# Front of a fused spectral and attention block: square roots and GpSimd powers in place of Ln and Exp, dummy matmuls between TensorE steps, a zeroed tile for the first ones, and a new order of the programs

### Which function is being tuned?

```python
def spectral(x):                      # theta, phi: 128 x 128
    real = x @ cos(theta + theta_noise)
    imag = x @ sin(phi + phi_noise)
    return sqrt(real * real + imag * imag)

x = x + 0.5 * spectral(layernorm(x))
y = layernorm(x)                      # eps 1e-5
n = layernorm(y) * g1 + b1            # 16 heads of 8, rope, causal window of 128 keys
h = y + attention(n) @ wo
x = x + h + ffn(layernorm(h) * g2 + b2)   # silu(n2 @ w1) * (n2 @ w3) @ w2, hidden 352
x = x + 0.5 * spectral(layernorm(x))
```

### What does the change do?

In the front the magnitudes take a Sqrt with scale 0.25 (which is half of the root), and the factor of the norms of x and of yn is a power of -0.5 on GpSimd; eps is put into the variance as a third group of the statistics. For yn the eps of both norms is folded: the variance gets eps + eps^2/(1 + eps), and g1 is scaled by (1 + eps)^-0.5. The norm of y stays Ln and Exp on ScalarE. ScalarE now loads four tables behind the sines' in place of three: sqrt, natural log and exp, silu, sqrt. The mask of the first group is made later in GpSimd's program. The first dummy matmuls read a tile that VectorE zeroes and are eight in place of five; a new step, fill, puts 17 dummy matmuls of 256 columns between TensorE's steps up to the first scores. The orders of all four engines' programs change, up to the end.

```diff
-EPS_GROUPS = (2, 3)
+EPS_IN_VAR = (EPS, EPS * EPS / (1.0 + EPS), EPS, EPS)
...
+            def x_power(k):
+                pool.wait_ge(x_mv[0], k + 1)
+                if k == 0:
+                    pool.wait_ge(consts_dve, 2)
+                n = width(k) // P
+                g.tensor_tensor(rstd[:, 0, rows(k)], mv[:, 0, rows(k), 1], const_col[:, 1:1 + n], ALU.pow).then_inc(x_rstd[0], 1)
+
+            def yn_power(k):
+                pool.wait_ge(x1_mv, k + 1)
+                n = width(k) // P
+                g.tensor_tensor(rstd[:, 2, rows(k)], mv[:, 1, rows(k), 1], const_col[:, 1:1 + n], ALU.pow).then_inc(yn_rstd, 1)
+
+            def scaled_g1():
+                pool.wait_ge(qkv_in, 16)
+                g.tensor_scalar(g1_scaled[:], g1, (1.0 + EPS) ** -0.5, None, ALU.mult).then_inc(g1_ready, 1)
...
+            x_power(0)
+            x_power(1)
+            x_power(2)
+            scaled_g1()
+            corner_masks()
+            yn_power(0)
             power(1)
             power(2)
+            yn_power(1)
+            ones_columns()
+            yn_power(2)
+            norm1(2)
+            rope_both()
             residual_input(0)
-            ones_columns()
-            norm1(2)
...
-            def mag_ln(k):
+            def magnitude(k):
                 act.wait_ge(*((z_ready[0], 1) if k == 0 else (z_pool, k)))
                 m = mag[:, 0, rows(k)]
-                activation(m, m, ACT.Ln, bias=const_col[:, 1:2]).then_inc(ln_z[0], 1)
...
+                activation(m, m, ACT.Sqrt, scale=0.25).then_inc(mag_ready[0], 1)
...
             turned_x(0)
             sines()
-            act.preload_act_table_set("natural_log_exp_and_others")
-            act.wait_ge(consts_dve, 5)
+            table("sqrt_and_others")
             square()
             turned_x(1)
             centred_weights()
-            x_ln(0)
-            mag_ln(0)
-            x_exp(0)
-            mag_exp(0)
+            magnitude(0)
             turned_x(2)
             square(1)
-            x_ln(1)
-            x_ln(2)
-            x_exp(1)
-            yn_ln(0)
-            mag_ln(1)
-            yn_exp(0)
-            mag_exp(1)
             square(2)
+            magnitude(1)
+            normedT(0)
+            magnitude(2)
+            table("natural_log_exp_and_others")
             y_ln(0)
-            normedT(0)
+            normedT(1)
+            y_ln(1)
             y_exp(0)
...
             x_stats_(0)
             x_stats_(1)
+            x_stats_(2)
             power()
-            x_stats_(2)
             x1_(0)
             x1_stats_(0)
             norm1(0)
             x1_(1)
             x1_stats_(1)
+            x1_(2)
             norm1(1)
             rotate(0, 0)
             rotate(0, 1)
             rope_first(0)
-            x1_(2)
+            x1_stats_(2)
...
             def keep_warm(n, bank):
-                pe.wait_ge(idents_made, 2)
+                pe.wait_ge(warm_made, 1)
...
+            def fill(n):
+                pe.wait_ge(xT_out[0], len(UNITS))
+                for _ in range(n):
+                    mm(TURN_BANK[:, 0:2 * P].rearrange("p (b n) -> p b n", b=2), warm[:, :], warm[:].unsqueeze(1).to_broadcast([P, 2, P]),
+                       start=True, stop=True)
...
-            keep_warm(5, OUT_BANK)
+            keep_warm(8, OUT_BANK)
...
             spectral(2)
             mask(0, 1)
+            fill(4)
+            fill(4)
+            normedT(0)
             mask(0, 0)
+            project(0, 0)
+            mask(0, 3)
             mask(0, 2)
-            normedT(0)
-            mask(0, 3)
-            project(0, 0)
             project(0, 1)
             normedT(1)
+            fill(4)
+            fill(3)
+            project(1, 1)
+            project(1, 0)
             values(0)
-            mask(1, 0)
+            score(0)
             values(1)
-            project(1, 0)
-            project(1, 1)
-            score(0)
+            fill(2)
             shift(0, 0)
             normedT(2)
...
```

More of the change, by code:

```diff
@@ L80, in build @@
         ident_b = sb("ident_b", [P, P], BF16)
+        warm = sb("warm", [P, P], BF16)
         ident_r = sb("ident_r", [P, P], FP32R)
@@ L84, in build @@
         first_mask = sb("first_mask", [P, FIRST_ENDS[-1]], BF16)
[L85 removed]
+        const_col = sb("const_col", [P, 3])
         raw = sb("raw", [P, 4, P])
@@ L108, in build @@
         st = sb("st", [P, 4, TILES, 9])
+        g1_scaled = sb("g1_scaled", [P, 1])
         mv = sb("mv", [P, 4, TILES, 2])
@@ L162, in build @@
         stored = tuple(sem(f"stored_{t}") for t in range(TILES))
-        zeroed, idents_made, centre_zeroed, centre_made, corner_made, first_zeroed, first_made, ones_made = (
-            sem(n) for n in ("zeroed", "idents_made", "centre_zeroed", "centre_made", "corner_made", "first_zeroed",
+        warm_made, zeroed, idents_made, centre_zeroed, centre_made, corner_made, first_zeroed, first_made, ones_made = (
+            sem(n) for n in ("warm_made", "zeroed", "idents_made", "centre_zeroed", "centre_made", "corner_made", "first_zeroed",
                              "first_made", "ones_made"))
-        consts_dve, eps_groups, ident_r_made, angle_step, angles_ready, spec_ready, spec_c_mm, spec_c_ready = (
-            sem(n) for n in ("consts_dve", "eps_groups", "ident_r_made", "angle_step", "angles_ready", "spec_ready", "spec_c_mm",
+        consts_dve, ident_r_made, angle_step, angles_ready, spec_ready, spec_c_mm, spec_c_ready = (
+            sem(n) for n in ("consts_dve", "ident_r_made", "angle_step", "angles_ready", "spec_ready", "spec_c_mm",
                              "spec_c_ready"))
@@ L259, in _, with corner_masks @@
             g.memset(first_mask[:], 0.0).then_inc(first_zeroed, 1)
[L261 to L272, removed]
+            def corner_masks():
+                pool.wait_ge(qkv_in, 16)
+                g.tensor_copy(corner[:], corner_raw).then_inc(corner_made, 1)
+                pool.wait_ge(first_zeroed, 1)
+                pool.wait_ge(corner_made, 1)
+                for j in (0, 2):
+                    at = FIRST_ENDS[j] - BQ * (j + 1)
+                    g.memset(first_mask[:, at - BQ:at], NEG)
+                for j, cs in ((0, 2 * BQ), (2, P)):
+                    at = FIRST_ENDS[j] - BQ
+                    dst = first_mask[:, at - (cs - BQ):at - (cs - BQ) + 2 * cs].rearrange("p (j c) -> p j c", c=cs)[:, :, cs - BQ:cs]
+                    ins = g.tensor_copy(dst, corner[:, 1:2, :].to_broadcast([P, 2, BQ]))
+                ins.then_inc(first_made, 1)
             def ones_columns():
@@ L346, in _ @@
             x2_power(1)
+            residual_sum(2)
             residual_sum(3)
@@ L359, in _, with table @@
             act.preload_act_table_set("trig_and_small")
[L361 to L369, removed]
+            def table(name):
+                act.preload_act_table_set(name)
             def turned_x(k):
@@ L378, in square @@
                            ACT.Square).then_inc(sq_out[0], 1)
-            def mag_ln(k):
+            def magnitude(k):
                 act.wait_ge(*((z_ready[0], 1) if k == 0 else (z_pool, k)))
                 m = mag[:, 0, rows(k)]
-                activation(m, m, ACT.Ln, bias=const_col[:, 1:2]).then_inc(ln_z[0], 1)
[L385 to L400, removed]
+                activation(m, m, ACT.Sqrt, scale=0.25).then_inc(mag_ready[0], 1)
             def y_ln(k):
-                log_var(1, 1, rows(k), x1_mv, k + 1, ln_y)
+                act.wait_ge(x1_mv, k + 1)
+                if k == 0:
+                    act.wait_ge(consts_dve, 2)
+                activation(ln_var[:, 1, rows(k)], mv[:, 1, rows(k), 1], ACT.Ln, bias=const_col[:, 0:1]).then_inc(ln_y, 1)
             def y_exp(k):
-                root(1, rows(k), ln_y, k + 1, y_rstd)
+                act.wait_ge(ln_y, k + 1)
+                activation(rstd[:, 1, rows(k)], ln_var[:, 1, rows(k)], ACT.Exp, scale=-0.5).then_inc(y_rstd, 1)
             def normedT(k):
@@ L410, in normedT @@
                 if k == 0:
-                    act.wait_ge(qkv_in, 16)
-                activation(n1T[:, cols(k)], YN_BANK[k][:, 0:width(k)], ACT.Identity, scale=g1, bias=b1).then_inc(n1T_out, 1)
+                    act.wait_ge(g1_ready, 1)
+                activation(n1T[:, cols(k)], YN_BANK[k][:, 0:width(k)], ACT.Identity, scale=g1_scaled[:, 0:1],
+                           bias=b1).then_inc(n1T_out, 1)
             def split_heads(k, c):
@@ L450, in h_ln @@
             def h_ln(t):
-                log_var(3, 2, slice(t, t + 1), h_mv, t + 1, ln_h)
+                act.wait_ge(h_mv, t + 1)
+                activation(ln_var[:, 3, t:t + 1], mv[:, 2, t, 1:2], ACT.Ln).then_inc(ln_h, 1)
             def h_exp(t):
-                root(3, slice(t, t + 1), ln_h, t + 1, h_rstd)
+                act.wait_ge(ln_h, t + 1)
+                activation(rstd[:, 3, t:t + 1], ln_var[:, 3, t:t + 1], ACT.Exp, scale=-0.5).then_inc(h_rstd, 1)
             def normed2T(t):
```

(150 more changed lines are left out.)

46 lines of the change are left out of this document (15 added, 31 removed).

### What does the profiler show before the change?

One profiled execution on the slowest core, in us unless ns is written; L12 is line 12 of the kernel. 1 busy time (PEld: TensorE's weight loads), 2 busy tenths in 40 slices (PEclk: granted clock), 3 DMA queues, 4 the chain that ended last, 5 costly groups with the idle time before them and its releaser, 6 DMA issues.

```text
span 59.4 us, 2434 instructions; the slowest of 8 cores (58.6 to 59.4 us)
## 1 busy us (share of the span) xinstructions
PE 50.6 (85%) x1018; PEld 38.3 (64%) x1018; DVE 43.7 (74%) x123; ACT 39.5 (66%) x112; POOL 18.8 (32%) x42
## 2 busy tenths in 40 slices
PE   0799997886976999999999999997997999999500
PEld 0245674364865877568568677767986999996200
DVE  1228565459669997999999999996999083779450
ACT  2604989999963988980689592683993154697720
POOL 4700052094099955000000020143515030093900
PEclk9999999999999999999999999999999999999997
DMA  0379799000000000000000000000000000000121
GB/s 0 110 242 54 237 390 338 24 0 0 11 11 0 0 0 0 11 0 0 11 0 0 11 0 0 11 0 0 11 0 11 0 0 11 0 0 0 44 79 53
DMA packets 1722, 2.48 MB, mean 42 GB/s; under 512 B 176, under 2 KB 1200, under 8 KB 1712
## 3 DMA queue, kind: packets, MB, share of 16 engines
q1 hardware_dynamic: 1568, 2.07, 12.6%
q10 hardware_dynamic: 144, 0.26, 1.2%
HBM read 2.07 MB, written 0.26 MB: 39 GB/s over the span
## 4 chain that ended last, share of the span: by engine, by line
PE 51%; ACT 17%; DVE 16%; POOL 6%; issue 6%; POOLq 0%; DVEq 0%
PE ps L966 8%; PE ps L850 7%; PE ps L955 7%; DVE nmax L690 6%; PE ps L900 5%; PE ps L987 4%; ACT mag L356 4%; DVE prob_T L704 3%; PE ps L935 3%; PE ps L1017 3%; PE ps L913 3%; PE ps L1008 2%; PE ps L855 2%; ACT ln_var L356 2%; ACT sq L356 2%
## 5 line engine op out<-in xcount | busy, mean ns | idle before, releaser
L356 ACT ACTIVATE prob<-ps 128x480 f32<-128x480 f32 (+1 forms) x20 | 10.3, 555 | 4.2 <-PE ps L966 4.0
L690 DVE TENSOR_REDUCE nmax<-ps 128x3 fp32r<-128x480 f32 (+2 forms) x24 | 11.8, 544 | 0.7 <-PE ps L955 0.6
L966 PE MATMUL ps<-nmax,ident_r 128*128 128x480 f32 (+2 forms) x24 | 8.7, 409 | 1.1 <-DVE nmax L690 0.8
L704 DVE STREAM_TRANSPOSE prob_T<-prob 128x960 f32<-128x960 f32 x7 | 8.1, 1161 | 0.1
L850 PE MATMUL ps<-ident_b 128*128 128x512 bf16 x14 | 6.3, 533 | 1.9 <-POOL ident_b L253 1.9
L987 PE MATMUL ps<-v_heads,prob_T 128*32 128x36 f32 x560 | 7.5, 202 | 0.3 <-issue 0.3
L987 PEld LDWEIGHTS ps<-v_heads,prob_T 128*32 128x32 f32 x560 | 6.4, 110 | 1.7 <-issue 1.3
L313 POOL TENSOR_TENSOR hxy<-h,x 128x128 f32<-128x128 f32 x4 | 1.8, 455 | 14.4 <-DVE h L721 14.4
L966 PEld LDWEIGHTS ps<-nmax,ident_r 128*128 128x128 f32 x24 | 4.0, 187 | 3.4 <-DVE nmax L690 1.5
L955 PE MATMUL ps<-rope,q_heads 32*128 32x160 f32 (+4 forms) x128 | 5.6, 304 | 0.0
L955 PEld LDWEIGHTS ps<-rope,q_heads 32*128 32x128 f32 x128 | 4.4, 185 | 0.8 <-ACT q_heads L356 0.3
(11 more groups left out here) (102 smaller groups left out, 103.8 us busy)
## 6 DMA issues: line engine op xcount, KB each, us to landing
late_sb<-late SPq DMA_DIRECT2D x1, 640.0 KB, 5.7
cos_sin<-tables SPq DMA_DIRECT2D x1, 512.0 KB, 4.3
qkv_sb<-qkv SPq DMA_DIRECT2D x1, 358.0 KB, 4.2
raw<-angles ACTq DMA_DIRECT2D x1, 256.0 KB, 3.4
out<-x SPq DMA_DIRECT2D x4, 64.0 KB, 1.6
xt<-x SPq DMA_DIRECT2D x2, 64.0 KB, 3.1
xt<-x SPq DMA_DIRECT2D x1, 128.0 KB, 3.4
```

The source lines that it names most:

```text
L356: return nc.scalar.activation(*a, **k)
L690: ins = v.tensor_reduce(nmax[:, g, i, m:m + n], src, AX, ALU.max, negate=True)
L704: v.transpose(prob_T[:, i:i + 2, at:at + n], prob[:, i:i + 2, 0:n]).then_inc(turned, 2)
L966: ins = mm(dst, ident_r[:, :], nmax[:, g, i, m:m + n].unsqueeze(2).to_broadcast([P, n, cs]), start=False, stop=True, skip_group_check=True)
```

### What were the times without the change?

| what | us |
|---|---|
| median of 3 runs | 61.58 (61.39 to 61.61) |
| the profiled execution, its own time | 61.44 |
| its span, slowest core | 59.4 (others from 58.6) |
| PE busy | 50.6 (85%) |
| DVE busy | 43.7 (74%) |
| ACT busy | 39.5 (66%) |
| POOL busy | 18.8 (32%) |

### What was expected?

The prediction took the ScalarE chain from first magnitudes to first scores as the bound, then VectorE. 61.58 less 0.9 (scores of group 0 earlier) and 0.2 (VectorE idle time) gave 60.5 us, range 59.5 to 61.6.

### What happened to the run time?

Slower: a run takes 1.6% more time than it did.

The changed kernel takes 62.48 us (median of 4 runs, 62.41 to 62.78), the kernel before 61.48 (61.38 to 61.61) in the same comparison: ratio 1.0163, 95% interval 1.0121 to 1.0205. It is 1.0 us slower. Every ratio here is taken against runs of the kernel before in the same comparison, without the runs in which a lower clock on one die made the time longer.

A forecast was written before the change was run, and what follows sets the result against it.

The forecast's parts named there:

- the term set to zero: Last two thirds of the kernel: the re-ordering was taken as neutral, with an uncertainty of half a microsecond.
- the scores of group 0 start 0.9 us earlier: Front: 0.4 us from n1T of unit 1 plus 0.46 from moving unit 1's values behind the first scores.
- a further 0.2 us won behind them: Between 17.6 and 23 us: earlier norm and transposes of unit 2 close some of VectorE's 0.55 us idle time.
- The norm of unit 2: Front: norm and transposes of unit 2 come over 1 us earlier, closing some of VectorE's idle time.
- Taking the Ln and Exp off ScalarE: Front chain: twelve small Ln and Exp and three Ln on magnitudes leave ScalarE, about 3.3 us in all.
- n1T of unit 0: Front: the first x1 loses two Ln and one Exp, about 0.7 us, so n1T comes about 0.9 earlier.
- For unit 1 the forecast: Front: the 1.28 us table load takes part of the gain back; n1T at about 13.35, 0.4 us earlier.
- the values of unit 1: Front: these 0.46 us of TensorE work move behind the first scores, bringing group 0's scores forward.
- The fills were taken as standing in waits: TensorE's front: the new fills stand in waits; no time was added for them.
- The way to the other side: Table load and GpSimd powers meet on unit 1's path, later VectorE or TensorE waits open: about 62.2 us; slower 0.12.

### Why the prediction of 60.5 us was wrong

**The main cause of the slower time is the new order of the four programs behind the first scores.** It costs 0.8 to 1.0 us on every core that no stall disturbs, whatever front stands ahead of it. (A stall is idle time of TensorE for which the profile shows no wait.) From the scores of group 0 to VectorE's last step core 3 takes 40.78 us in the kernel before, 41.72 with the whole change, 41.74 with the old front and the new order, 41.71 with the new front, no fills and the new order, and 40.87 with the new front, no fills and the old order. The last kernel takes 61.50 us, exactly what the kernel before takes (ratio 1.0011, 0.9968 to 1.0053); with the new order instead, and nothing else changed, it takes 62.23 (ratio 1.0108, 1.0037 to 1.0179).

The 0.94 us lost there and 0.20 us gained ahead of it leave 0.74, and the mean span of the eight cores grew by 0.7 (59.1 to 59.8); the kernel's time grew by 1.0 (0.74 to 1.26 by its interval). It goes by the slowest core, and in the profiled execution that one lost another 0.40 us, 0.35 of it inside one run of small matmuls.

**The step that failed is the term set to zero.** The prediction took the re-ordering of the last two thirds as neutral, within half a microsecond. It was the largest term of all, 0.94 us. The profile before held a warning: behind the first scores TensorE and VectorE are both nearly full (between the scores of groups 1 and 4 TensorE works 13.81 of 14.00 us and VectorE 13.54), so that the order had 0.2 to 0.5 us there to give and much more to lose. Behind the scores of group 1 the same 858 matmuls kept TensorE busy for 33.71 us instead of 32.83, waits shorter than a matmul's modelled length included, while its listed idle time stayed (2.46 against 2.38). VectorE idles 1.20 us between the scores of groups 1 and 4 instead of 0.46, mostly on scores that TensorE hasn't made yet, and 0.6 us more of its busy time and 1.1 more of ScalarE's are left for the stretch behind the last scores, which grew by 0.35 us.

**Which single step of the order does it is not settled.** Moving one pair of transposes of VectorE ahead of the maxima it was put behind left the time at 62.50 us and exchanged the wait on scores for a wait on an exp. Moving a shift (the matmul that adds the negative maximum) and an output projection of TensorE forward gave 62.42 us, with 0.1 us won in the last stretch. No single move gave the loss back; that the programs hold each other at several points at once would fit, and is not shown. A kernel with only the tail's order put back took 62.68 us, but it stalled on issue on all cores and decides nothing.

**The front gained a fifth of what was forecast.** The prediction had the scores of group 0 start 0.9 us earlier and a further 0.2 us won behind them. From the first step on the angles to these scores the quickest core takes 11.84 us before and 11.64 after, 0.20 earlier, and the stretch behind them goes from 5.57 to 5.55. The norm of unit 2, forecast over 1 us earlier, starts 11.65 us after the angles instead of 11.97.

- Taking the Ln and Exp off ScalarE was right in direction: n1T of unit 0 comes 0.54 us earlier (0.9 forecast), and ScalarE's share of the chain fell from 17% to 7%.
- For unit 1 the forecast was 0.4 us earlier, and n1T comes 0.38 later. Not because of the table load: it ends at 13.11 on core 3, and n1T starts at 13.78, released by TensorE. The path went through VectorE and GpSimd instead. VectorE's norm of unit 1 took 0.64 us instead of 0.35, as a copy of GpSimd's ran beside it; with that copy moved behind the next power the norm took 0.35 again, and n1T and the scores came 0.29 and 0.28 us earlier. The prediction took the norm's length from the kernel before, where no copy ran beside it. The rest of the miss is read from the trace and no run isolates it. Unit 1's squares are ready 5.30 us after the angles, but GpSimd makes unit 0's power first and starts their sum at 5.95 (5.55 before). The root then waits for that sum (until 6.40) and stands behind the squares of unit 2 (until 6.39), so that unit 1's x is updated at 6.85, only 0.16 us earlier than before. That update takes 0.48 us instead of 0.35, again beside GpSimd, and the power 0.59 us against 0.49 for the Ln and Exp that it replaces.
- The Trainium skill, "SBUF — State Buffer", section "Who interferes with whom", says that VectorE and GpSimd share a pair of SBUF ports as an exclusive lock, and that a tensor_scalar of VectorE can hold or wait for it. The trace agrees for the copy: 0.64 us with GpSimd's copy beside the norm, 0.35 without. It does not for every operation: in the kernel before the same norm took 0.35 us although a tensor_scalar of GpSimd's, started 0.34 us earlier, ran beside it from beginning to end. There the measurement decides.
- That the values of unit 1 could move behind the first scores at no cost was right: the stretch behind did not grow, and from n1T of unit 1 to the scores it is 0.58 us shorter (0.46 forecast), which turned n1T's 0.38 us of delay into 0.20 of gain.

**The fills were taken as standing in waits, and that holds only inside the whole change.** There they cost nothing that shows in the trace: without them its stretches are the same to 0.02 us and the granted clock is 1.00 with and without; the ratios, 1.0163 with and 1.0108 without them, have intervals that overlap. With the new front and the old order they cost 0.83 us (62.33 against 61.50 without them), since TensorE then stalls on issue, by 0.26 to 1.30 us on all eight cores, against 0.34 and 0.62 on two cores without the fills.

**The way to the other side that the prediction named** was 62.2 us by the table load and the powers meeting on unit 1's path while new waits open later. The time was close to that. Its second half is what happened. Of its first half the powers did queue on unit 1's path, but the table load was not on it. What was missing is its weight: an unmeasured re-ordering of two nearly full engines called for a far larger chance of slower.

### What carries over to other kernels?

A re-ordering of engines that are already 95% busy is not a neutral term: little can be won and a microsecond can be lost, and its price must be measured apart from the change that it comes with. Cut both traces at the same landmark instructions and compare the stretches. Four of five repeated here within 0.02 us from core to core, where the absolute start of the first scores differed by 0.8, and they showed where the loss lay before any experiment. When GpSimd gets new steps or a new order, look at what VectorE does at that moment, since a step of its path can nearly double (0.35 to 0.64 us here), and at what now queues behind the new steps. And do not take a busy engine's idle time for its slack: short waits count as busy here.

### What did the runs show of the hardware?

TensorE lost 0.2 to 1.3 us on some cores to idle time that the trace puts down to issue, within or shortly behind its long runs of small matmuls (80 to 160 of 36 columns, each with its own weight load). Where it struck depended on the whole program. It was on two cores at about 40 us in the kernel before (0.31 and 0.58 us), on three at 41 us with the old front and new order (0.71 to 1.26 in all), and on all eight at 47 us with fills ahead of the old tail, some of them at 36 us too. With the whole change nothing is listed as issue, but two cores lost 0.22 and 0.35 us in the same way. The same run of 80 small matmuls behind the scores of group 4, on core 3 and on core 2:

```profile
42.59 0.93 PE L990 MATMUL ps<-v_heads,prob_T 128*32 128x36 f32 x80
```

```profile
43.01 1.28 PE L990 MATMUL ps<-v_heads,prob_T 128*32 128x36 f32 x80
```

With the new front and the old order, deleting the 17 fill matmuls and their 17 weight loads some 30 us ahead of the place took the listed stalls from eight cores to two.

The Trainium skill, "Runtime: NRT & Kernel Launch", section "Instruction fetch mechanics", says that instructions come in blocks of 16 KiB by DMA and that crossing a block is mostly hidden. The profiles here count 8 instruction transfers of 0.13 MB in all on one queue, which is 16 KiB each. With the old front and the new order the transfer ahead of the stall starts at 38.4 to 38.6 us on the three cores that stall and at 36.8 to 37.0 on the five that don't. It ends 1.3 to 1.4 us ahead of the end of the stall, however, and in the kernel before it is also late on cores that lose next to nothing. So a link between stalls and instruction transfers fits, and no run shows which causes which.
